# Causal scores by four row quarters, and preparation moved out of the stage starts

## The diff under test

Keys stay as projected, in `KT0`: 32 partitions for each of four heads. A unit's scores are four matmuls of 32 rows, from partitions 0, 32, 64 and 96 into banks 0 to 3; the three-row slopes and key steps lie at each of the four starts, so a bias matmul goes from each quarter as well, and the mask is added once for each head. Units alternate between the two halves of the same four banks, and TensorE waits for the exponentials of the unit before. ScalarE copies keys with one instruction in place of four.

Of the loads, the first batch of x goes ahead of the feed-forward weight. The rounding of that weight goes into steps 1 to 4 of the first causal batch, and its turning to the start of the linear stage. Zeroing and the first statistics of the banded stage go to the end of the causal stage and into the linear stage, with some tiles at other addresses.

```diff
-            return ps[:, 2 * (u % 2):2 * (u % 2) + 2, 0:2 * nk].rearrange("p a (h k) -> p a h k", h=2)
+            return ps[:, 0:4, T * (u % 2):T * (u % 2) + st.keys(st.unit(u)[0])[1]]
...
-                heads = 4 if t == 0 else 2
-                for a in range(4 // heads):
-                    o = ps[:, 2 * (u % 2) + a, :].rearrange("p (h k) -> p h k", h=heads)
-                    pe.matmul(o, queries, KH[:, j, heads * a:heads * (a + 1), 0:nk], start=True, stop=False)
-                    for h in range(heads):
-                        slope = slopes_b[:, 4 * w + heads * a + h:4 * w + heads * a + h + 1].to_broadcast([3, P])
-                        pe.matmul(o[:, h, :], slope, key_steps[:, T - nk:T], start=False, stop=False)
-                    last = pe.matmul(o[:, :, nk - P:nk], ident_b,
-                                     later_b.rearrange("p (o k) -> p o k", o=1).to_broadcast([P, heads, P]),
-                                     start=False, stop=True)
+                if not (isinstance(b, int) and b == 0 and u == 0):
+                    pe.wait_ge(st.probs_ready, b * st.units + u)
+                o = scores_at(st, u)
+                rows = [slice(DH0 * h, DH0 * (h + 1)) for h in range(4)]
+                parts = [slice(DH0 * h, DH0 * h + 3) for h in range(4)]
+                for h in range(4):
+                    pe.matmul(o[:, h, :], QT[rows[h], j, t * P:(t + 1) * P], KT0[rows[h], j, 0:nk], start=True, stop=False)
+                for h in range(4):
+                    pe.matmul(o[:, h, :], slopes_b[parts[h], 4 * w + h:4 * w + h + 1].to_broadcast([3, P]),
+                              key_steps[parts[h], T - nk:T], start=False, stop=False)
+                for h in range(4):
+                    last = pe.matmul(o[:, h, nk - P:nk], ident_b, later_b, start=False, stop=True)
...
-                    last = by_head(act, o, n)
+                    last = act.copy(KT0[:, n, :], o[:, 0:T])
...
-            PREP_AT = {(0, 5): [0], (0, 6): [1], (0, 7): [2], (1, 1): [3], (1, 2): [4], (1, 3): [5]}
+            PREP_AT = {(0, 1): [6], (0, 2): [7], (0, 3): [8], (0, 4): [9], (0, 5): [0], (0, 6): [1], (0, 7): [2], (1, 1): [3], (1, 2): [4], (1, 3): [5]}
...
-            for t in (QBD, bKT, VW, PB[0], PB[1]):
-                ch.done(pool.memset(t, 0.0))
...
-            through_fp8(dve, ch, raw_f.rearrange("p a (b c) -> p (a b) c", c=P), prep_tmp, blockmax, blockinv,
-                        16).then_inc(prep_ready[0], 1)
+        def dve_prep_fp8(dve, ch, part):
...
+                elif own:
+                    ln_stats(dve, ch, banded, 0)
+                else:
+                    if before:
+                        for t in range(TT):
+                            ln_apply(dve, banded, 0, t).then_inc(banded.xn_ready, 1)
...
+            for t in (bKT, PB[0], PB[1], VW[:, 12:, :, :]):
+                ch.done(pool.memset(t, 0.0))
             ch.fresh()
             ln_newton(pool, ch, lin_norm, 0)
+            pool.wait_ge(prep_free, 3 * KT_D + 1)
+            ch.done(pool.memset(VW[:, 0:12, :, :], 0.0))
+            pool.sem_inc(zero_keys, 1)
...
-            sp.dma_start(raw_f, w_ffn).then_inc(prep_loaded[0], 16)
             sp.dma_start(X[:, 0:TT, :], x_in[:, 0:TT, :]).then_inc(s_x0, 16)
             sp.dma_start(Wqkv0, w_qkv0).then_inc(s_w, 16)
...
+            sp.dma_start(Wo0, w_o0).then_inc(s_wo, 16)
+            sp.dma_start(raw_f, w_ffn).then_inc(prep_loaded[0], 16)
             sp.dma_start(X[:, TT:NT, :], x_in[:, TT:NT, :]).then_inc(s_x, 16)
...
-            pool.memset(KH0, 0.0).then_inc(zero_keys, 1)
             pool_attention(pool, ch, causal)
+            ch.fresh()
+            pool.wait_ge(causal.x_done, NT)
+            ch.done(pool.memset(QBD, 0.0))
```

More of the change, by code:

```diff
@@ L68, in constants @@
     for part in range(3):
-        c[part, C_SLOPE:C_SLOPE + NH0] = (left.view(np.uint32) & 0xFFFF0000).view(np.float32)
-        left = left - c[part, C_SLOPE:C_SLOPE + NH0]
+        high = (left.view(np.uint32) & 0xFFFF0000).view(np.float32)
+        c[part::DH0, C_SLOPE:C_SLOPE + NH0] = high
+        left = left - high
     d = np.arange(WIDE)[None, :] - WIN - p % BLK
@@ L427, in decoder @@
         VE = area(scr, 4096, TT, D, parts=4 * WIN)
-        KH0 = area(W, 18432, KT_D, 4 * T).rearrange("p j (h k) -> p j h k", k=T)
+        KT0 = area(W, 20480, KT_D, T)
         KH1 = area(W, 0, KT_D, 8 * T).rearrange("p j (h k) -> p j h k", k=T)
-        key_steps = area(scr, 6656, T, dt=BF16, parts=3)
-        slopes_b = area(scr, 6784, NH0, dt=BF16, parts=3)
+        key_steps = area(scr, 6656, T, dt=BF16)
+        slopes_b = area(scr, 6784, NH0, dt=BF16)
         later_b = area(scr, 6800, P, dt=BF16)
@@ L700, in pe_attention @@
         def pe_attention(pe, st, w_in, w_out):
-            KH = KH0 if st.causal else KH1
             def copied(b, items, fill=None):
@@ L736, in scores @@
                         pe.wait_ge(st.keys_ready, b * KT_D + (j + 1))
-                queries = QT[:, j, t * P:(t + 1) * P]
-                heads = 4 if t == 0 else 2
-                for a in range(4 // heads):
-                    o = ps[:, 2 * (u % 2) + a, :].rearrange("p (h k) -> p h k", h=heads)
-                    pe.matmul(o, queries, KH[:, j, heads * a:heads * (a + 1), 0:nk], start=True, stop=False)
-                    for h in range(heads):
-                        slope = slopes_b[:, 4 * w + heads * a + h:4 * w + heads * a + h + 1].to_broadcast([3, P])
-                        pe.matmul(o[:, h, :], slope, key_steps[:, T - nk:T], start=False, stop=False)
-                    last = pe.matmul(o[:, :, nk - P:nk], ident_b,
-                                     later_b.rearrange("p (o k) -> p o k", o=1).to_broadcast([P, heads, P]),
-                                     start=False, stop=True)
+                if not (isinstance(b, int) and b == 0 and u == 0):
[10 more added lines that the diff above has]
+                    last = pe.matmul(o[:, h, nk - P:nk], ident_b, later_b, start=False, stop=True)
                 last.then_inc(st.scores_ready, 1)
@@ L854, in exponentials @@
                 for h in range(4):
-                    last = act.activation(PR[:, u % 2, h, 0:nk], scores_at(st, u)[:, h // 2, h % 2, :], ACT.Exp,
+                    last = act.activation(PR[:, u % 2, h, 0:nk], scores_at(st, u)[:, h, :], ACT.Exp,
                                           bias=negmax[:, u % 2, h:h + 1],
@@ L885, in order @@
                 return mine[0] + s + mine[1] + extra.get(i, [])
-            act.wait_ge(zero_keys, 1)
             st.run(act, order, work, pass_on, mine=st.by_scalar)
@@ L893, in dve_attention @@
             dve.sem_inc(st.on_ready, 1)
-            dve.tensor_copy(key_steps, cst[0:3, C_REL:C_REL + T])
-            dve.tensor_copy(slopes_b, cst[0:3, C_SLOPE:C_SLOPE + NH0])
+            dve.tensor_copy(key_steps, cst[:, C_REL:C_REL + T])
+            dve.tensor_copy(slopes_b, cst[:, C_SLOPE:C_SLOPE + NH0])
             dve.tensor_scalar(later_b, cst[:, C_TRI:C_TRI + P], FAR, None, ALU.mult).then_inc(ident_ready, 1)
@@ L905, in maxima @@
                 dve.wait_ge(st.scores_ready, b * st.units + (u + 1))
-                dve.tensor_reduce(negmax[:, u % 2, :].rearrange("p (a h) -> p a h", a=2), scores_at(st, u), AX.X, ALU.max,
+                dve.tensor_reduce(negmax[:, u % 2, :], scores_at(st, u), AX.X, ALU.max,
                                   negate=True).then_inc(st.negmax_ready, 1)
@@ L937, in work @@
                 if kind == "prep":
-                    return dve_prep_int8(dve, ch, n // 3, n % 3)
+                    return dve_prep_int8(dve, ch, n // 3, n % 3) if n < 6 else dve_prep_fp8(dve, ch, n - 6)
                 if kind in WKV_STEPS:
@@ L1000, in dve_attention @@
             ch.fresh()
+            ln_stats(dve, ch, st, 0)
+            normalise_x(0)
             if st.causal:
                 dve_wkv_start(dve, ch)
-            ln_stats(dve, ch, st, 0)
-            normalise_x(0)
             st.run(dve, order, work, pass_on, mine=lambda kind, n: not st.by_scalar(kind, n), head=lambda b: ch.fresh())
@@ L1108, in fp8_round @@
             return dve.tensor_tensor(src, src, tmp, ALU.subtract)
[L1110 to L1115, removed]
         def pe_banded(pe):
@@ L1219, in step @@
                         work(i, *item)
-            pe.wait_ge(zero_keys, 2)
+            pe.wait_ge(zero_keys, 1)
             st.over(pe, step)
@@ L1271, in step @@
                         work(i, *item)
-            act.wait_ge(zero_keys, 2)
+            act.wait_ge(zero_keys, 1)
             st.over(act, step)
@@ L1363, in step @@
                         normalise_x(i + 2)
-            ch.fresh()
-            ln_stats(dve, ch, st, 0)
-            normalise_x(0)
             st.over(dve, step)
@@ L1382, in step @@
                     ln_newton(pool, ch, st, i + 2)
-            ch.fresh()
-            ln_newton(pool, ch, st, 0)
-            for t in (QBD, bKT, VW, PB[0], PB[1]):
```

(50 more changed lines are left out.)

## What the kernel has to compute

```python
x = x + attn(layernorm(x))          # causal, 16 heads of 32, ALiBi bias
#   attn = q @ k.T / sqrt(32) + slopes[h] * (j - i), -inf where j > i; softmax; @ v; @ W_o
x = x + wkv(layernorm(x), ctx)      # a recurrence over the 256 tokens
x = x + qdq_fp8(layernorm(x)) @ qdq_fp8(weight).T
x = x + banded_attn(layernorm(x))   # 32 heads, window of 8
x = x + cross_attn_int8(layernorm(x), ctx)
x = x + moe(layernorm(x))           # 8 experts, two for each token
```

## Where the time went without the edit

| what | value |
|---|---|
| median of 3 runs | 2482.28 us (2481.39 to 2487.75) |
| profiled execution, its span | 2487.05 us, 2485.2 us |
| PE, DVE, ACT busy over the span | 87%, 70%, 49% |
| 0 to 20 us: PE busy, DVE busy, DMA | 0.00, 12.93 us, 381 GB/s |
| 300 to 500 us (causal): PE, DVE, ACT busy; clock | 196.81, 148.39, 91.41 us; 0.99 |
| 640 to 680 us (linear): PE, DVE, POOL busy; clock | 24.11, 30.78, 17.50 us; 0.69 |
| 720 to 760 us (into banded): PE, DVE, POOL busy; clock | 17.65, 18.72, 16.48 us; 0.79 |

### Profiler output for the unedited kernel

The page is one execution under the profiler, slowest core; times in us unless marked ns, Lnnn a source line. Parts: engine busy times, 40 slices in busy tenths (PEclk is TensorE's granted clock), DMA queues, the critical chain, the costliest instruction groups (busy, mean ns, idle before and its releaser), DMA issues.

```text
span 2485.2 us, 35474 instructions
## 1 busy us (share of the span) xinstructions
PE 2173.9 (87%) x11480; PEld 1677.5 (67%) x11480; DVE 1746.6 (70%) x2715; ACT 1217.8 (49%) x2246; POOL 676.3 (27%) x892
## 2 busy tenths in 40 slices
PE   5999999993577999999769999981599999999997
PEld 3666666652235877788547888871488888888885
DVE  3467777778763666665556777532499999999996
ACT  2444444441443333344223344222488888888884
POOL 1021112112333011010121212113235555555452
PEclk9999999996698999999889999855799999999998
DMA  5000000000600000000053343207213332233110
GB/s 217 1 1 9 8 8 8 2 8 16 268 1 13 13 12 12 13 16 15 16 98 82 84 89 75 47 18 330 86 39 136 146 138 82 105 140 136 45 42 9
DMA packets 85465, 160.65 MB, mean 65 GB/s; under 512 B 39482, under 2 KB 64314, under 8 KB 81152
## 3 DMA queue, kind: packets, MB, share of 16 engines
q1 hardware_dynamic: 68448, 113.75, 14.7%
q0 software_dynamic: 11312, 35.55, 4.0%
q10 hardware_dynamic: 5616, 10.23, 1.4%
HBM read 98.51 MB, written 33.18 MB: 53 GB/s over the span
## 4 chain that ended last, share of the span: by engine, by line
PE 78%; DVE 9%; POOL 4%; ACT 3%; issue 3%; DMA 1%; SPq 1%; DVEq 0%; ACTq 0%; POOLq 0%; PEldq 0%
PE ps L691 23%; PE ps L2411 8%; PE ps L2413 8%; PE ps L2412 8%; PE ps L1141 4%; PE ps L1460 4%; PE ps L767 3%; PE ps L741 3%; PE ps L1163 2%; PE ps L697 2%; PE ps L1444 1%; PE ps L727 1%; PE ps L2406 1%; POOL sorted_rows L2295 1%; PE ps L1152 1%
## 5 line engine op out<-in xcount | busy, mean ns | idle before, releaser
L2525 DVE TENSOR_TENSOR ring<-W,ring 128x1024 fp32r<-128x1024 f32 x390 | 468.6, 1248 | 30.6 <-ACT ring_last L2485 19.4
L2485 ACT CAST ring<-W 128x1024 fp32r x390 | 397.7, 1052 | 124.3 <-PE ps L2413 115.4
L691 PE MATMUL ps<-scr,W 128*128 128x256 f32 (+1 forms) x1408 | 333.4, 381 | 9.7 <-DVEq L1800 2.6
L691 PEld LDWEIGHTS ps<-scr,W 128*128 128x128 f32 (+1 forms) x1408 | 248.6, 186 | 45.7 <-issue 4.2
L691 PE MATMUL ps<-W,scr 128*128 128x512 f32 x512 | 246.4, 626 | 8.2 <-DVEq L1808 4.8
L2411 PE MATMUL ps<-ring,rows_turned 128*128 128x512 f32 x546 | 217.0, 397 | 6.4 <-DVE ring L2525 6.4
L2413 PE MATMUL ps<-ring,rows_turned 128*128 128x512 f32 x546 | 214.5, 393 | 0.0
L2412 PE MATMUL ps<-ring,rows_turned 128*128 128x512 f32 x546 | 214.3, 393 | 0.0
L2569 POOL TENSOR_SCALAR scr<-scr,cst 128x512 f32<-128x512 f32 x38 | 135.4, 3563 | 198.9 <-ACT scr L2468 198.7
L554 POOL TENSOR_TENSOR small<-small 128x2 f32<-128x2 f32 x120 | 35.3, 294 | 560.2 <-DVE small L547 554.0
L691 PEld LDWEIGHTS ps<-W,scr 128*128 128x128 f32 x512 | 97.7, 200 | 111.4 <-issue 99.6
(11 more groups left out here) (303 smaller groups left out, 4693.1 us busy)
## 6 DMA issues: line engine op xcount, KB each, us to landing
W<-in_w SPq DMA_DIRECT2D x16, 2048.0 KB, 12.1
W<-in_wo SPq DMA_DIRECT2D x8, 2048.0 KB, 17.4
sorted_rows<-scr POOLq DMA_DIRECT2D x1, 10062.0 KB, 43.6
rowb<-sorted_rows ACTq DMA_DIRECT2D x39, 256.0 KB, 2.7
query_rows<-q_high SPq DMA_DIRECT2D x64, 128.0 KB, 3.0
key_rows<-k_high SPq DMA_DIRECT2D x64, 128.0 KB, 3.2
W<-in_w_qkv SPq DMA_DIRECT2D x2, 3072.0 KB, 12.6
W<-in_ctx_t SPq DMA_DIRECT2D x8, 512.0 KB, 3.8
```

Of the source, the lines that this page charges most:

```text
L691: last = pe.matmul(o, w(k), x(k), start=(k == 0), stop=(k == KT_D - 1))
L2485: act.copy(ring[slot][:, 0, :], chunk_of_weights(off[c >= UPS], c)).then_inc(ex["chunk_high"], 1)
L2525: dve.tensor_tensor(ring[slot][:, 1, :], chunk_of_weights(off[c >= UPS], c), ring[slot][:, 0, :].bitcast(F32), ALU.subtract).then_inc(ex[" ...
```

## A guess before measuring

TensorE was taken to set the pace in the causal stage, busy 197 of 200 us. The sum was 2482 - 22 (scores) - 15 (start) - 18 (banded entry) + 3 (linear entry) = 2430 us, range 2402 to 2456.

## On the chip

The edit saved 3.0% of the run time.

The kernel after takes 2407.42 us (2404.47 to 2413.10), against 2482.87 us before: a ratio of 0.9696 (95% interval 0.9673 to 0.9718), some 75 us less. The profiled execution took 2413.1 us, its span is 2411.3. In the kernel before the scores are L741, the biases L744, the masks L745 and the projections L691.

The account below looks back on a forecast made before the run.

Parts of the forecast that it names:

- the three terms of the moved work: Start, entry to the banded stage and entry to the linear stage: 15 and 18 us less, 3 us more.
- the term of the scores: Causal stage, scores by quarters: 4 us a batch, 32 us over eight batches, counted as 22 us less.
- eight short passes at 0.117 us each: Scores of a 256-key unit by quarters: with last columns, biases and masks some 1.7 us, against 2.8, 1.1 us less.
- nothing for units with 128 keys: Scores of 128-key units in the causal stage: no gain, and about 0.1 us paid for the split mask.
- only part of it would come off: Causal stage: 22 of 32 us counted, as VectorE is late more often and the new wait's margin is 0 to 2 us.
- the fear of a slower kernel: Causal units: quarters run one behind another, the new wait holds TensorE 1.5 us in each of 64; 2548 us, chance of slower 0.04.
- the start: Kernel start, x loaded second: projections 20 us earlier, 5 paid back for rounding in the first batch; 15 us less in the sum.
- the way into the banded stage: After the linear stage: TensorE's 19.4 us gap nearly all goes with statistics and zeroing done beforehand, 18 us less.
- the way into the linear stage: Entry to the linear stage: 3 us more, for extra turns and memsets.

## Afterwards

### Why the prediction was right, and which term was too small

The forecast was 2430 us, within 2402 to 2456; 2407.4 was measured. The direction and the three terms of the moved work held; the term of the scores was half of what it should have been, 22 us where the new scores alone brought 46. That the time still fell in the range, 5 us above its lower end, is partly luck: TensorE saved far more than was reckoned, and a larger part of it was lost again. Had all of it come off, the sum would have been 2482 - 83 - 30 = 2369 us, outside the range.

**The main cause of the gain is that the four quarters of the array, of 32 rows each, work side by side.** With the new scores alone in the old kernel the time fell by 46 us (2486.2 to 2440.1). With the same matmuls sent through one quarter, the new kernel took 2495.8 us instead of 2407.4, so without the overlap nothing is left of the gain; its units take 2.59 us with 256 keys and 1.54 with 128, much the same as before (2.79 and 1.51). In the traces the eight f32 passes of a unit with 256 keys took 0.54 us by four quarters and 1.83 us by one, 3.4 times as long. The 88 us between these two kernels are more than the overlap alone: TensorE's granted clock was lower by one quarter as well (0.88 against 0.91 over the causal stage).

**The step that was mis-sized: eight short passes at 0.117 us each, "1.1 us less" a unit, and nothing for units with 128 keys.** That price came from full-height matmuls with 32 columns, 16 in 1.87 us, whose 16 weight loads take 1.98 us. It was wrong for quarters, where the loads lie side by side as the passes do: eight loads take 0.31 us by four quarters and 1.59 by one, while a single one takes 0.18 to 0.19 in both. The Trainium skill says as much in TensorEngine Tiling (Array Packing), section Key Properties: "Different tiles can execute LdWeights and Matmul in parallel". The traces here agree, with 0.31 against 1.59 us for the loads and 0.54 against 1.83 for the passes. Eight passes took 0.54 us with 256 columns and 0.33 with 128, where the prediction had 0.94 for their loads alone. The biases by quarters shrank too, from 0.64 to 0.22 us a unit of 256 keys. So the units fell from 2.8 to 0.99 us and from 1.51 to 0.73, which is 1.8 and 0.8 us less and not 1.1 and -0.1. The units of a batch save 10.4 us of TensorE, not 4.

**That only part of it would come off, because VectorE is late and because of the new wait, held in kind; the lower clock was not in the sum.** Eight batches at 10.4 us are 83 us, and 46 came off in the run with the scores alone. A batch in which VectorE has no WKV work went from 64.5 to 55.1 us, nearly all of it; those with it went from between 64.6 and 67.6 to between 59.0 and 62.8. There TensorE stood 2.0 us behind a copy by VectorE, and in several batches the clock was then at its lower level for some microseconds: the eight projection passes behind it took 6.29 us, and 3.68 where TensorE hadn't stood. Moving that copy to ScalarE took another 15 us off (2392.4 us). Waiting itself is the smaller part of the loss: over the causal stage of the run with the scores alone, TensorE was idle 15 us more than before (64.6 to 79.9), and its busy time fell by 59 us and not by 83 (535.2 to 475.8). Some 6 of these 24 are the work ahead of each unit's scores, which got 0.09 us longer 64 times; the rest goes with the granted clock, 0.90 where it had been 0.94. The new wait for the exponentials, the core of the fear of a slower kernel, cost 0.9 us in a usual batch of the kernel after, 12.6 us in all, and not 1.5 us in each of 64 units.

**The moved work came out as forecast.** The sum had 15 for the start, 18 for the way into the banded stage and -3 for the way into the linear stage, 30 us. With the moved work alone 33 us came off. In the traces: the first projection starts 18.7 us earlier (35.30 to 16.64) and the rounding of the weight costs some 5 us in the first batch (from the first projection to one and the same projection of the next batch, here at 76.05, it takes 59.4 us, and 54.2 with the new scores but without the rounding); the way from the linear into the banded stage shrank by 18.6 us; the way into the linear stage grew by 4.5 us, as GpSimd zeroes tiles for 4.45 us ahead of the first layer norm.

### What to carry to other kernels

Where a contraction has 32 rows, four such matmuls can go through the four quarters of the array at once: the passes over zero-padded keys took 1.9 us in a unit of 256 keys, those by quarters 0.54. Price them by their columns over four, and not by full-height passes with few columns: eight passes of 256 columns took 1.83 us one behind another, a quarter of that is 0.46, and 0.54 was measured; for 128 columns it is 0.25 (from 0.99) and 0.33. Before counting such a gain at full, look for the engine that comes next, and for what TensorE's clock does once TensorE has to wait: here the two took nearly half back, and one late copy that an idler engine could do was worth 15 us. Work that only prepares a stage is worth moving where its engine idles, but look at what stands behind it there, as with the zeroing ahead of the first layer norm.

### What the runs showed of the hardware

A short idle of TensorE can be followed by a loss larger than itself. In the kernel after, TensorE stood from about 310.4 to 312.4 us; the granted clock of 310 to 320 us was 0.69, so for a part of it at the lower of its two levels, and the work behind the wait took 3.4 us longer ((2.64 - 1.87) + (6.29 - 3.68)). With the copy that it waited for moved to ScalarE, the wait was gone and the batch ran at 1.00. But the idle time doesn't settle it: one batch earlier TensorE stood for the same 2.0 us, up to 252.98, and the same work behind it took 1.87 and 3.68 us.

The clock also fell with TensorE busy all the time. With all heads through one quarter (the same view by stretches):

```profile
240.00:250.00 10.00, 10.00 (x57) 6.64 (x57) 7.80 (x8) 2.58 (x10) 4.71 (x10) 0.83 0.00 0
```

In these 10 us, and in the 20 before them, TensorE has no idle time, and yet the projection that takes 3.68 us elsewhere took 5.32 (from 242.42). One whole batch of that kernel, 209.5 to 283.6 us, ran at 0.88 with 73.34 of 74.10 us busy. The kernel before shows it as well, if less: its batch from 286.7 to 354.3 ran at 0.97, with 66.53 of 67.60 us busy and no wait above 0.61 us. In the steady batches of the kernel with four quarters the low clock came after waits of 1.6 to 2.0 us. What lowers the clock of a busy TensorE was not tried.
